# Four passes of a graph network: preparation and passes as one program, first gathers behind the T stores

## The chip, the cores and the metric

The kernel runs on one core of a Trainium2 chip. The metric is device microseconds for one launch. Before the change the median of three runs is 2681.79 us (2678.43 to 2682.31).

## What is computed

A graph network of three layers on 50000 nodes with 256 features, with 25000 edges, then a residual and a layer norm:

```python
h = x @ W_in + b_in
deg = jnp.maximum(segment_sum(ones, dst, n), 1.0)[:, None]
for l in range(3):
    agg = segment_sum(h[src], dst, n) / deg
    h = relu(agg @ W_agg[l] + h @ W_self[l] + b_hid[l])
out = layernorm(x + h @ W_out + b_out)
```

All of it is float32. Weights and activations are split into a high part and a rest, and a product is three products (high by high, high by rest, rest by high).

## The kernel before, in words

The nodes are cut into 131 groups of 384 rows (3 rows to each of 128 partitions). For each layer two tables stand in DRAM: T (`t_tab`, the messages h @ W_agg, a row for each node) and P (`p_tab`, h @ W_self + bias, stored transposed). Each pass makes the tables of one layer from those of the layer before.

- `prepare_constants_and_weights` (lines 158 to 334) loads the weights, folds W_in into layer 0 (line 323), makes the biases (lines 298 to 307, TensorE lines 328 to 334), the split parts of b_out (lines 271 to 276, the spreading DMA of line 211, and line 304), and the edges' buckets and numbers (lines 280 to 293).
- `first_pass_and_buckets` (410) transposes the rows of x (632), splits them on ScalarE (509) and VectorE (537), multiplies (350 for T, 382 for P), and stores T (456) and P (458) from SyncE. Beside it the edges are sorted into 262 buckets of 128 slots: VectorE makes a one-hot (555), TensorE counts (652), VectorE reads the rank (563) and works out the place (575), POOL scatters (491). Two columns of edges go with each group until the 196 columns are done. VectorE splits the weights of layers 1 and 2 (`split_weights`, 579) beside groups 2 and 3.
- `middle_pass` (760) runs twice. POOL copies a group's indices (717 to 720) and gathers two times 128 rows of T (724), four groups ahead. ScalarE (838) and VectorE (887) scale them by the inverse degree and split them. TensorE sums them for each node (932), VectorE adds P (755), ScalarE and VectorE split the result (739, 745), TensorE makes the next T and P (350, 382), ScalarE evacuates them (847, 854) and SyncE stores them (802, 804). In the first of these passes VectorE also makes the inverse degrees (899 to 906) from a table that SyncE loads (781).
- `last_pass` (960) gathers in the same way, but multiplies in float32 without splits (1143, 367), adds x (1094) and norms the rows; SyncE loads x (130) and P (987) and stores the output.

Each of the five functions has a block of its own with a program for each engine. At the end of a block SyncE waits for all stores, and all engines meet at a barrier. The order within an engine is written out by hand: in each step the functions are called in a fixed order, each for a group so many steps ahead, and semaphores carry the dependences. `Steps.run` unrolls the first steps, has a loop in the middle and unrolls the last steps. `load_first_p` (337) loads the first two P groups of the next pass before the barrier. A general path (1165) follows for overfull buckets; it does nothing with these inputs.

Of the kernel before, what the change touches and what calls it, by code (L numbers as in the profile page):

```python
# [30 lines left out]
class Memory:  # L31
    pass
# [125 lines left out]
def prepare_constants_and_weights(nc, m):  # L158
    EK, EFULL, EREST = m.EK, m.EFULL, m.EREST
    with ExitStack() as ctx:  # L160
        def sem(name):
            return ctx.enter_context(nc.semaphore("prep_" + name))

        win_s, w0_s, w_in_s = sem("w_in_in"), sem("layer0_in"), sem("weights_in")
        rows_s, edges_s, first_s = sem("rows_in"), sem("edges_in"), sem("first_constants")
        const_s, dve_s, act_s, pe_s = sem("constants"), sem("dve"), sem("act"), sem("pe")
        parts_s, bo3_s, pads_s = sem("b_out_parts"), sem("b_out_3"), sem("edge_pads")
        bin_s, win_t_s, bias0_s, late_s = sem("b_in_spread"), sem("w_in_transposed"), sem("bias0"), sem("late_rows")
        zeros_s, empty_s = sem("zeros"), sem("empty_slots")
        block = ctx.enter_context(nc.Block())  # L170

        @block.sync
        def _(sp):
            def load_layer(l, sem_):
                sp.dma_start(m.w_f[l][:, :, 0:D],
                             m.w_self[l].rearrange("(c p) n -> p c n", p=P)).then_inc(sem_, 16)
                sp.dma_start(m.w_f[l][:, :, D:WIDE],
                             m.w_agg[l].rearrange("(c p) n -> p c n", p=P)).then_inc(sem_, 16)

            sp.dma_start(m.win_f[:, :, :], m.w_in.rearrange("(c p) n -> p c n", p=P)).then_inc(win_s, 16)  # L180
            load_layer(0, w0_s)
            sp.dma_start(m.brows[0:1, :], m.b_hid.rearrange("(o l) n -> o (l n)", o=1)).then_inc(rows_s, 16)
            sp.dma_start(m.bo_row[0:1, :], m.b_out.rearrange("(o n) -> o n", o=1)).then_inc(rows_s, 16)
            with nc.allow_non_contiguous_dma(reason="256 numbers"):
                sp.dma_start(m.bin_c[:, :], m.b_in.rearrange("(c p) -> p c", p=P)).then_inc(rows_s, 16)
            sp.wait_ge(pads_s, 2)

            for column, array in ((m.tgt_i, m.src), (m.src_i, m.dst)):
                even = EFULL // 16 * 16
# [1399 lines left out]
```

## Time and profile before

| | |
|---|---|
| median of three runs | 2681.79 us |
| the profiled execution, its own time | 2677.73 us |
| its span | 2675.9 us |
| TensorE, VectorE, ScalarE, POOL busy | 97%, 68%, 62%, 52% |
| mean DMA rate over the span | 267 GB/s |

The span goes from the first instruction to the last one. Busy shares are of the whole span; the first pass ends at about 708 us, the second at about 1394, the third at about 2077. TensorE (PE) matmuls overlap in the records: one begins before the end of the last. A row of a timeline gives start, duration, engine and line, and in brackets how long the engine was idle before and what released it. PEclk is the granted TensorE clock, 1.00 being 2.4 GHz.

### The profile page before, as it was taken

The numbers are of one execution on the slowest core, as the hardware profiler recorded it, in microseconds if no ns is written. First come the engines' busy times: TensorE is split into PE (matmuls) and PEld (weight loads), VectorE is DVE, ScalarE is ACT, GpSimd is POOL, SyncE is SP. The second block draws the span as 40 slices with busy tenths as digits, with TensorE's granted clock in tenths as the row PEclk, the third lists the DMA queues.
The fourth block names the chain that finished last, engine by engine and source line by source line (L and its number), as shares of the span: only waits on it lengthen the run. The fifth ranks groups of instructions, "written<-read, shape, count | busy, mean of one in ns | idle before, by whom it ended". The sixth has DMA issues, their size and how long they took to land. (4 is left out here: it accounts for less than half of the span.)

```text
span 2675.9 us, 66795 instructions
## 1 busy us (share of the span) xinstructions
PE 2605.5 (97%) x17970; PEld 2541.5 (95%) x17970; DVE 1816.9 (68%) x5230; ACT 1652.3 (62%) x3411; POOL 1389.7 (52%) x2374
## 2 busy tenths in 40 slices
PE   8999999999899999999989999999999899999997
PEld 7999999999799999999989999999999788889896
DVE  6666666643477777777756666666665577777775
ACT  2333333333366666666656666666666588888887
POOL 3444444400255555555526666666663677677764
PEclk9999999999899999999999999999999899999998
DMA  5666666666588888888867888888887699999997
GB/s 185 224 217 224 218 223 218 224 244 242 196 298 295 297 296 298 296 297 296 293 239 257 270 273 270 268 270 270 270 272 257 226 320 321 312 317 321 315 319 237
DMA packets 292883, 714.83 MB, mean 267 GB/s; under 512 B 53293, under 2 KB 73075, under 8 KB 292835
## 3 DMA queue, kind: packets, MB, share of 16 engines
q1 hardware_dynamic: 248835, 637.19, 66.8%
q0 software_dynamic: 44000, 77.07, 11.2%
q8 instruction: 22, 0.36, 0.1%
q14 instruction: 26, 0.21, 0.0%
HBM read 379.57 MB, written 360.64 MB: 277 GB/s over the span
## 5 line engine op out<-in xcount | busy, mean ns | idle before, releaser
L724 POOL DMA_INDIRECT gath<-t_tab,idx x786 | 831.2, 1057 | 475.1 <-POOL inv L720 226.8
L755 DVE TENSOR_TENSOR v_buf<-ps,in_buf 128x768 f32<-128x768 f32 x393 | 376.0, 957 | 477.9 <-PE ps L932 355.9
L350 PE MATMUL ps<-w_hi,hT_hi 128*128 128x256 f32 x2358 | 679.0, 288 | 0.0
L350 PE MATMUL ps<-w_hi,hT_lo 128*128 128x256 f32 x2358 | 661.4, 280 | 0.0
L350 PE MATMUL ps<-w_lo,hT_hi 128*128 128x256 f32 x2358 | 660.7, 280 | 0.0
L382 PE MATMUL ps<-hT_hi,w_hi 128*128 128x384 f32 x1572 | 529.7, 337 | 0.0
L382 PE MATMUL ps<-hT_hi,w_lo 128*128 128x384 f32 x1572 | 529.5, 337 | 0.0
L382 PE MATMUL ps<-hT_lo,w_hi 128*128 128x384 f32 x1572 | 529.1, 337 | 0.0
L854 ACT ACTIVATE p_out<-ps,bias_c 128x384 f32<-128x384 f32 x524 | 276.4, 579 | 324.3 <-PE ps L382 324.3
L350 PEld LDWEIGHTS ps<-w_lo,hT_hi 128*128 128x128 f32 x2358 | 446.7, 189 | 0.0
L350 PEld LDWEIGHTS ps<-w_hi,hT_hi 128*128 128x128 f32 x2358 | 446.5, 189 | 0.0
L350 PEld LDWEIGHTS ps<-w_hi,hT_lo 128*128 128x128 f32 x2358 | 444.8, 189 | 0.0
L518 ACT ACTIVATE p_out<-ps,bias_c 128x384 f32<-128x384 f32 x262 | 138.3, 579 | 455.6 <-PE ps L382 455.6
L717 POOL COPY idx<-slot_src 128x2 int32 (+1 forms) x393 | 138.2, 352 | 464.0 <-DVE gath_lo L887 237.6
L367 PE MATMUL ps<-wo_f,t_out 128*128 128x256 f32 x1572 | 361.4, 380 | 0.0
L491 POOL DMA_INDIRECT slot_tab<-edge_num,edge_slot x196 | 195.0, 995 | 296.4 <-DVE edge_slot L575 287.1
L367 PEld LDWEIGHTS ps<-wo_f,t_out 128*128 128x128 f32 x1572 | 289.6, 190 | 39.8
L382 PEld LDWEIGHTS ps<-hT_hi,w_hi 128*128 128x128 f32 x1572 | 296.1, 188 | 0.0
L382 PEld LDWEIGHTS ps<-hT_lo,w_hi 128*128 128x128 f32 x1572 | 295.6, 188 | 0.0
L382 PEld LDWEIGHTS ps<-hT_hi,w_lo 128*128 128x128 f32 x1572 | 295.5, 188 | 0.0
L932 PE MATMUL ps<-pick,gath_hi 128*128 128x192 f32 x1048 | 244.6, 273 | 26.2 <-DVE gath_lo L887 26.2
L847 ACT ACTIVATE t_out<-ps 128x768 f32<-128x768 f32 x262 | 213.5, 815 | 76.8 <-PE ps L350 75.7
(130 smaller groups left out, 4617.7 us busy)
## 6 DMA issues: line engine op xcount, KB each, us to landing
t_tab<-t_out SPq DMA_DIRECT2D x393, 384.0 KB, 4.5
p_tab<-p_out SPq DMA_DIRECT2D x393, 384.0 KB, 3.7
in_buf<-p_tab SPq DMA_DIRECT2D x393, 384.0 KB, 5.1
in_buf<-in_x SPq DMA_DIRECT2D x130, 384.0 KB
x_buf<-in_x SPq DMA_DIRECT2D x130, 384.0 KB
out<-p_out SPq DMA_DIRECT2D x130, 384.0 KB
lo_rows<-lo_tab SPq DMA_DIRECT2D x131, 128.0 KB, 5.0
gath<-t_tab,idx POOLq DMA_INDIRECT x786
```

The lines of the kernel that those rows point to most:

```text
L350: last = nc.tensor.matmul(out, h[:, q, c, j * P:(j + 1) * P], w[layer][:, c, D:WIDE], start=n == 0, stop=n == 3 * C - 1)
L367: last = nc.tensor.matmul(m.ps[:, bank + j // 2, (j % 2) * D:(j % 2) * D + D], m.t_out[:, q, c * GROUP + j * P:c * GROUP + (j + 1) * P], m ...
L382: last = nc.tensor.matmul(out, w[layer][:, c, f * P:(f + 1) * P], h[:, q, c, :], start=n == 0, stop=n == 3 * C - 1)
L491: nc.gpsimd.indirect_dma_start(out=m.slot_tab[:, :], out_offset=bass.IndirectOffsetOnAxis(ap=m.edge_slot[:, b:b + 1], axis=0), in_=m.edge_ ...
L518: last = nc.scalar.activation(m.p_out[:, q, f * GROUP:(f + 1) * GROUP], m.ps[:, PT + f, 0:GROUP], ACT.Identity, bias=m.bias_c[:, 0, f:f + 1])
L717: nc.gpsimd.tensor_copy(m.idx[:, s, :], m.slot_src[:, two]).then_inc(self.index_done, 1)
L724: nc.gpsimd.indirect_dma_start(out=m.gath[:, HALVES * s + h, :], out_offset=None, in_=m.t_tab[self.layer - 1][:, :], in_offset=bass.Indire ...
L755: self.nc.vector.tensor_tensor(m.v_buf[:, q, :].rearrange("p (c n) -> p c n", c=C), m.ps[:, bank:bank + C, 0:GROUP], m.in_buf[:, q, :].rea ...
L847: nc.scalar.activation(m.t_out[:, q, :], two_banks(m, T, COLS), ACT.Copy).then_inc(t_evacuated, 1)
L854: last = nc.scalar.activation(m.p_out[:, q, f * GROUP:(f + 1) * GROUP], m.ps[:, PT + f, 0:GROUP], ACT.Identity, bias=m.bias_c[:, layer, f: ...
L932: last = nc.tensor.matmul(half_columns(m, V + c, h), rows[:, q, h, c * P:(c + 1) * P], m.pick[:, q, h, :].rearrange("p (j n) -> p j n", j= ...
```

## The change

All five functions now return a stage with one function for each engine, and `fast_passes` calls them in one block:

```diff
+def fast_passes(nc, m):
+    with ExitStack() as ctx:
+        prep = prepare_constants_and_weights(nc, m, ctx)
+        first = first_pass_and_buckets(nc, m, ctx, prep)
+        second = middle_pass(nc, m, ctx, 1, prep, first)
+        third = middle_pass(nc, m, ctx, 2, prep, second)
+        last = last_pass(nc, m, ctx, prep, third)
+        block = ctx.enter_context(nc.Block())
+        @block.sync
+        def _(sp):
+            prep.sync(sp)
+            first.sync(sp)
+            second.sync(sp)
+            third.sync(sp)
+            last.sync(sp)
...
```

The semaphores `stored` of the first three passes are split into `t_stored` and `p_stored`. The ends of the blocks are replaced by waits at the head of each stage:

```diff
# Gathering.gather
+        if isinstance(place.g, int) and place.g == 0:
+            for q in range(2):
+                pool.wait_ge(self.before.t_stored[q], 16 * ((m.NG + 1 - q) // 2))
# middle_pass, sync
             if layer == 1:
+            sp.wait_ge(before.rows_out, 16 * m.RT)
                 for q in range(2):
                     load_lo(q, q)
-            a.steps.run(sp, step, lead=3)
             for q in range(2):
-                sp.wait_ge(stored[q], 32 * ((m.NG + 1 - q) // 2))
+            sp.wait_ge(before.p_stored[q], 16 * ((NG + 1 - q) // 2))
+        a.steps.run(sp, step, lead=3)
# middle_pass, gpsimd
+        if layer == 1:
+            pool.wait_ge(before.rows_done, 1)
+        else:
+            pool.wait_ge(before.gath_lo_done, NG)
+            pool.wait_ge(before.picked, NG)
# middle_pass, scalar
-                    wait(act, stored[q], 32 * n)
+                wait(act, t_stored[q], 16 * n)
...
                     wait(act, p_multiplied, g + 1)
+                wait(act, p_stored[q], 16 * n)
...
+        act.wait_ge(prep.late_s, 16 * LAYERS)
+        act.wait_ge(before.p_multiplied, NG)
+        for q in range(2):
+            act.wait_ge(before.t_stored[q], 16 * ((NG + 1 - q) // 2))
+            act.wait_ge(before.p_stored[q], 16 * ((NG + 1 - q) // 2))
# middle_pass, vector
+        dve.wait_ge(before.p_multiplied, NG)
# middle_pass, tensor
+        if layer == 1:
+            pe.wait_ge(before.rows_done, 1)
+            pe.wait_ge(prep.w_lo_s, LAYERS)
+        pe.wait_ge(before.t_evacuated, NG)
+        pe.wait_ge(before.p_evacuated, NG)
```

`last_pass` has the same waits; its two first loads of x are issued ahead of SyncE's wait for P, and POOL waits for `p_stored` before it writes `p_out`.

In the preparation the load of x group 0 goes ahead of the small rows and the edges, and that of group 1 ahead of the later weights; winT is copied first on VectorE; the PSUM banks are numbered so that the preparation and the first pass don't share one too early. What the first step needs stays, the rest moves into the first pass:

```diff
# first_pass_and_buckets, gpsimd
+        pool.wait_ge(prep.ready_s, 1)
+        pool.wait_ge(prep.empty_s, 16)
# scalar, evacuate_p and step
+                if isinstance(g, int) and g == 0:
+                    act.wait_ge(prep.bias_c_s, 1)
...
+            if isinstance(i, int) and i == 0:
+                prep.later_weights_hi(act, 1 + r)
# vector, step
                 onehots(i, 2 * r + 3)
                 places(i, 2 * r + 1)
+            if isinstance(i, int) and i == 0 and r == 0:
+                prep.bias_rows(dve)
                 evacuate_t(i, r)
+            if isinstance(i, int) and i == 0 and r == 0:
+                prep.bias_to_columns(dve)
                 if isinstance(i, int) and i == 1:
-                    split_weights(1 + r)
+                prep.later_weights_lo(dve, 1 + r)
+            if isinstance(i, int) and i == 1 and r == 1:
+                prep.b_out_parts(dve)
# tensor, step
                 if isinstance(i, int) and i < 0:
                     transposes(i, r)
+                prep.bias_products(pe)
+                pe.wait_ge(prep.ready_s, 1)
                     return
                 ranks(i, 2 * r)
                 transposes(i, r)
+            if isinstance(i, int) and i == 0 and r == 0:
+                prep.weights_0(pe)
                 messages(i, r)
                 totals(i, 2 * r)
                 ranks(i, 2 * r + 1)
+            if isinstance(i, int) and i == 0 and r == 0:
+                prep.bias_columns(pe)
                 selves(i, r)
                 totals(i, 2 * r + 1)
# sync, between, turn 0, behind the waits for the scatters
+                prep.b_out_spread(sp)
# vector, between, turn 3
+                prep.b_out_rows(dve)
```

`bias_rows` is lines 298 to 301, `bias_products` lines 328 to 330, `bias_columns` lines 331 to 334, `bias_to_columns` lines 305 to 307, `b_out_parts` lines 271 to 276, `b_out_spread` line 211, `b_out_rows` lines 302 to 304 of the kernel before; `weights_0` waits for both parts of the layer 0 weights. `ready_s` is given when `num_f` (line 293) is made. The number of matmuls, gathers, loads and stores is the same.

## Rows read from the trace of the kernel before

**Rows 1.** The page: chain that ended last by line, and DMA issues (us to landing).
```profile
DMA in_buf<-p_tab 4%; PE ps L367 4%; DMA out<-p_out 3%; PE ps L1143 2%; DVE y_buf L1094 1%; ACT square L1038 1%; PE ps L361 1%; ACT p_out L1060 1%; SPq L130 0%; ACT t_out L1052 0%; POOL gath L724 0%; SPq L987 0%; DVEq L39 0%; DVE v_buf L755 0%; DVE pick_f L1082 0%
...
t_tab<-t_out SPq DMA_DIRECT2D x393, 384.0 KB, 4.5
```

**Rows 2.** Waits, whole span: engine, line, waited for: us in total, times, longest.
```profile
DVE junk L563 <- PE ps L652: 95.5, 192, 1.7
...
PE ps L932 <- DVE gath_lo L887: 26.2, 4, 11.3
...
PE ps L1143 <- DMA gath<-t_tab,idx: 9.3, 1, 9.3
```

**Rows 3.** Windows: us, busy PE, PEld, DVE, ACT, POOL, then PEclk, DMA share, GB/s.
```profile
18.00:30.00 12.00, 9.99 (x60) 9.75 (x61) 5.86 (x18) 2.94 (x5) 2.75 (x5) 0.72 0.27 92
30.00:700.00 670.00, 670.00 (x5008) 668.92 (x5007) 415.65 (x1173) 225.28 (x385) 229.78 (x387) 1.00 0.65 226
...
2100.00:2676.00 576.00, 552.45 (x2831) 498.24 (x2829) 423.00 (x1622) 494.70 (x1437) 388.37 (x757) 0.99 0.91 306
...
2080.00:2081.00 1.00, 0.00 (x0) 0.00 (x0) 0.45 (x2) 0.00 (x0) 0.38 (x1) 0.63 0.70 181
```

**Rows 4.** Timeline, seam from the first to the second pass (start, us, what).
```profile
705.53 0.33 SPq L456 DMA_DIRECT2D t_tab<-t_out  x1
...
708.24 0.33 SPq L458 DMA_DIRECT2D p_tab<-p_out  x1
711.02 12.16 SPq L781 DMA_DIRECT2D lo_rows<-lo_tab  x5
...
712.33 1.05 POOL L724 DMA_INDIRECT gath<-t_tab,idx  x1 [0.98 <-POOL lo L718]
...
714.00 0.36 DVE L899 SCALAR_TENSOR_TENSOR junk<-lo_rows,lo,ones_f 128x128 f32<-128x128 f32 x1 [8.50 <-DMA lo_rows<-lo_tab]
...
716.51 0.91 ACT L838 ACTIVATE gath_hi<-gath,inv 128x256 fp32r<-128x256 f32 x2 [8.29 <-DMA gath<-t_tab,idx]
...
718.38 0.53 PE L932 MATMUL ps<-pick,gath_hi 128*128 128x192 f32 x1 [11.26 <-DVE gath_lo L887]
```

**Rows 5.** Timeline, seam from the second to the third pass.
```profile
1390.62 0.33 SPq L802 DMA_DIRECT2D t_tab<-t_out  x1
...
1397.00 1.03 POOL L724 DMA_INDIRECT gath<-t_tab,idx  x1 [0.89 <-POOL inv L720]
...
1402.92 0.53 PE L932 MATMUL ps<-pick,gath_hi 128*128 128x192 f32 x1 [11.08 <-DVE gath_lo L887]
```

**Rows 6.** Timeline, seam from the third to the last pass.
```profile
2074.25 0.33 SPq L802 DMA_DIRECT2D t_tab<-t_out  x1
...
2080.62 1.02 POOL L724 DMA_INDIRECT gath<-t_tab,idx  x1 [0.88 <-POOL inv L720]
...
2084.78 1.62 PE L1143 MATMUL ps<-pick_f,gath 128*128 128x192 f32 x4 [9.32 <-DMA gath<-t_tab,idx]
```

**Rows 7.** DMA issues from 1390 to 1391 us, median us to landing last.
```profile
t_tab<-t_out SPq DMA_DIRECT2D x1, 384.0 KB, 2.3
```

**Rows 8.** Timeline, preparation and first steps.
```profile
6.66 0.68 DVE L263 COPY winT<-ps 128x512 f32<-128x512 f32 x1
...
7.40 5.86 PE L323 MATMUL ps<-w_f,winT 128*128 128x512 f32 x8 [2.62 <-DVE winT L263]
...
13.62 0.36 DVE L293 TENSOR_TENSOR num_f<-e_rest,src_i 128x196 f32<-128x196 f32 x1
...
22.74 0.56 PE L350 MATMUL ps<-w_hi,hT_hi 128*128 128x256 f32 x1
...
26.39 0.34 PE L382 MATMUL ps<-hT_hi,w_hi 128*128 128x384 f32 x1
```

**Rows 9.** Windows of the b_out splits and of bias_rows, columns as in rows 3.
```profile
8.04:9.84 1.80, 1.80 (x3) 0.67 (x2) 1.66 (x7) 0.00 (x0) 0.00 (x0) 1.00 0.94 284
15.63:17.20 1.57, 0.00 (x0) 0.00 (x0) 1.53 (x5) 0.58 (x1) 0.00 (x0) 1.00 0.00 0
```

More of the change, by code:

```diff
@@ new lines, in bias_products, with bias_columns @@
+    def bias_products(pe):
+        t = nc.tensor
+        pe.wait_ge(bin_s, 1)
+        for h in range(C):
+            t.matmul(m.ps[:, B_IN, :], m.bin_b[:, h, :], m.w_f[0][:, h, :], start=h == 0, stop=h == C - 1)
+        pe.wait_ge(rows_s, 48)
+        t.matmul(m.ps[:, B_HID, 0:D], m.ones_f[0:1, :], m.brows[0:1, 0:D], start=True, stop=True).then_inc(pe_s, 1)
+    def bias_columns(pe):
+        pe.wait_ge(bias0_s, 1)
+        for c in range(C):
+            last = nc.tensor.transpose(m.ps[:, B_COL, c * P:(c + 1) * P], m.bias0[:, c * P:(c + 1) * P],
+                                       m.ident[:, :])
+        last.then_inc(pe_s, 1)
@@ new lines, in first_pass_and_buckets, with column @@
+    rank_read, place_done, counted = sem("rank_read"), sem("place_done"), sem("counted")
+    scattered = [sem(f"scattered{e}") for e in range(4)]
+    copied, issue, tables = sem("copied"), sem("issue"), sem("tables")
+    table_in, places_done, table_turned = sem("table_in"), sem("places_done"), sem("table_turned")
+    rows_done, rows_out = sem("rows_done"), sem("rows_out")
+    CHANGE = EK // 4 - 1
+    def column(i, e):
+        k = 4 * i + e
+        if isinstance(k, int) and not 0 <= k < EK:
+            return None
+        return k, e % 4, i + e // 4
@@ L824, in _ @@
[L824 removed]
+            prep.gpsimd(pool)
+            first.gpsimd(pool)
+            second.gpsimd(pool)
+            third.gpsimd(pool)
+            last.gpsimd(pool)
         @block.scalar
         def _(act):
[L828 to L840 removed]
@@ L859, in step @@
-            def step(i, r):
-                split_gathered_hi(i, r)
-                if place := at(i, r, 1):
-                    a.split_hi(act, place, p_multiplied)
-                evacuate_t(i, r)
-                evacuate_p(i, r)
-            a.steps.run(act, step, lead=2)
+            prep.scalar(act)
+            first.scalar(act)
+            second.scalar(act)
+            third.scalar(act)
+            last.scalar(act)
         @block.vector
         def _(dve):
-            v = nc.vector
@@ L908, in step @@
-            def step(i, r):
-                make_pick(i, r)
-                if place := at(i, r, 1):
-                    a.make_v(dve, place, V)
-                split_gathered_lo(i, r)
-                if layer == 1:
-                    invert_degrees(i, r)
-                if place := at(i, r, 1):
-                    a.split_lo(dve, place)
-            a.steps.run(dve, step, lead=3)
+            prep.vector(dve)
+            first.vector(dve)
+            second.vector(dve)
+            third.vector(dve)
@@ L1165, in general_path @@
+            prep.tensor(pe)
+            first.tensor(pe)
+            second.tensor(pe)
+            third.tensor(pe)
+            last.tensor(pe)
 def general_path(nc, m):
```

1481 lines of the change are left out of this document (757 added, 724 removed).

## The prediction

> **What bounds the kernel now.** I read the page first. Its chain of work that ended last is broken up among many short steps; only the DMA steps, 8% of the span, stand out, and all of them belong to the last pass [rows 1]. The waits of TensorE come next: in the whole execution it waits 26.2 us in 4 waits for gathered rows before line 932 (the longest 11.3) and once 9.3 us for a gather before line 1143 [rows 2]. These are the starts of passes 2, 3 and 4. The stage windows say what lies between: in the first pass TensorE is busy for 670.00 of 670 us from 30 us on, in the last pass for 552 of 576 us with the DMA engines at 0.91 [rows 3]. So the first three passes are TensorE's, the last is shared by DMA and TensorE, and what a change of order can win lies at the preparation and at the three seams. A seam that opens earlier moves everything behind it by as much.
>
> **The seams before.** At the first seam the last T store is issued at 705.53 and the last P store at 708.24; behind the barrier the first lo_rows load goes out at 711.02, the first gather at 712.33, ScalarE splits at 716.51 and TensorE starts at 718.38, having been idle for 11.26 us [rows 4]. Second seam: T store 1390.62, gather 1397.00, TensorE 1402.92 [rows 5]. Third: 2074.25, 2080.62 and 2084.78 [rows 6]. From first gather to TensorE it is 6.05, 5.92 and 4.16 us (the last pass has no split). That chain stays; the question is only when it begins.
>
> **Part 1, gathers wait for T alone.** The index copies of the first group no longer stand behind a barrier, so POOL waits at the T semaphores with its indices ready. At the second seam the last T store, with hardly anything else moving, takes 2.3 us from issue to landing [rows 7]. In traffic the median over the execution is 4.5 us [rows 1]. I take 2.3, since each seam's last T store is issued when the loads of rows have run out, and keep 4.5 as the other end. With 0.1 us for the wait, the first gather goes at 1393.0 in place of 1397.00: 4.0 us. At the third seam: 2074.25 + 2.4 = 2076.65 against 2080.62: 4.0 us. Nothing else is later there: the P store at the second seam is issued some 2.3 us behind T (as the 2.7 of the first seam [rows 4]) and so lands near 1395.3, before the gathers do, and it is what ScalarE's new waits on P want. The two x_buf loads of the last pass move ahead of the gathers; before, they had been issued just ahead of them too (DMA share 0.70 in that microsecond [rows 3]), so I charge nothing, at most 0.5.
>
> The Trainium skill (DMA: Bandwidth & Descriptors, the section Anatomy of one DMA, which is of the GpSimd path) puts a DMA at a fixed 2.0 us, most of it the receipt of the write, plus its bytes at 436 GB/s; for these 384 KB that is an estimate of 2.9 us. By it each seam would win 0.6 us less, 1.8 in all; the row has 2.3 us and I stay with the row.
>
> At the first seam another branch decides. The gather could go at 705.53 + 2.4 = 707.95, 4.4 earlier, and its rows would reach ScalarE 4.18 later [rows 4], at 712.1. But ScalarE also wants the inverse degrees. Their load needed 2.98 us from issue to line 899 [rows 4]; SyncE can issue it behind the last P store at 708.6, so line 899 starts at 711.6, and two such instructions of 0.36 and a reciprocal later, at some 712.5, the inverses are there. The last P store's 384 KB stand before it in the same queue, up to 0.5 us more. ScalarE then starts at 712.5 to 713.0 in place of 716.51: 3.5 to 4.0, I take 3.7. **The seams give 3.7 + 4.0 + 4.0 = 11.7 us**; with T landing at 4.5 it would be 11.7 - 6.6 = 5.1.
>
> **Part 2, the start.** Before, the winT copy ran at 6.66, behind the spreading of b_in, and the products of line 323 from 7.40 for 5.86 us; the edge arithmetic ended at 14.0 (line 293), messages of group 0 started at 22.74, and its self product at 26.39 [rows 8]. The products had been idle for 2.62 us, so the transposes had ended at 4.8 [rows 8]. Now winT is copied right then, so the products start near 5.6 and end near 11.5. That needs the layer 0 weights, 768 KB with W_in, and I take them as landed by 5.6; if not, a microsecond goes. VectorE does the column of b_in later, and the edge arithmetic without the b_out splits: those take VectorE from 8.04 to 9.84, 1.8 us [rows 9]. One x tile has been put before the edge loads, 0.4 us of SyncE's issuing. I get num_f at about 13, w_lo at 14.5 and the first one-hots at 15. TensorE meanwhile transposes group 0 (12.9) and makes the bias products (about 15.5), so the transposes of group 1 start at 16.3 and the messages at 17.4, 5.3 us before the old 22.74.
>
> Not all of this is kept. In the first step VectorE now does bias_rows only after the second column's ranks, near 20.9, and these instructions took 1.57 us [rows 9]; until then TensorE stands before bias_columns, from about 19.9 to 22.5. The self product starts at 23.0 in place of 26.39: **3.4 us**. The clock comes in here: the granted clock was 0.72 in 18 to 30 us [rows 3], since TensorE had stood still before the barrier. My 3.4 assumes the upper level, 2.4 GHz. If the 2.6 us stall brings the lower level, 1.2 GHz, the start gives 1.3; if the stall is shorter than I think, up to 5.3. I put **3.0** in the sum. The moved x load, the ready and empty_slots waits of POOL, the later placing of w_hi 1 and 2 on ScalarE (1 us each) cost nothing: ScalarE has several idle microseconds in each group, and POOL only waits for VectorE's places.
>
> **Part 3, what is moved into the first pass.** The five b_out instructions (1.8 us) follow the split of w_2 (1.2 us) in one step. VectorE waits for TensorE's ranks 0.50 us on average before line 563 [rows 2], and it cannot run 3 us late unseen: the evacuation of T comes late once and TensorE waits: **-0.5 us** (bounds 0 and -1.8). The spreading DMA stands on SyncE behind the wait for the scatters, where SyncE waits anyway; b_out_rows, two copies, has many groups until the last pass. Splitting stored into T and P semaphores adds a wait to ScalarE before the P evacuation: the P store of two groups ago was issued more than 8 us before, so it is met. If such a wait took 0.05 us, ScalarE still has idle time in every group.
>
> **Sum:** 11.7 + 3.0 - 0.5 = 14.2 us. Against the profiled execution's own time, 2677.73 us (span 2675.9 and 1.8 around it), that is 2663.5. This execution was 4.1 us faster than the median of the runs shown, 2681.79; against the median it is **2667.6**, and I forecast 2667. One execution differs from the next by some 4 us, so 0.2% (5.4 us) is about what can be told from no change.
>
> **Rivals.**
> - *T lands late (0.15).* Last T store 4.5 us, or the gathers held up by the P store, lo_rows and x_buf traffic that now runs beside them. For it: the median of 393 stores. Against it: the row at the seam itself. The gain is 14.2 - 6.6 = 7.6, time 2674.2.
> - *The clock stays up (0.13).* At the third seam the clock falls only in the microsecond from 2080 [rows 3], some 5 us after TensorE stopped, and the new stall is about 5.3 us. If it ends before the fall, the first groups of the last pass, and the start, run at 2.4 GHz: 3 us at the seam, 2 at the start, and up to 3 if the stall in step 0 vanishes. 17 to 22 us gained, 2660 to 2665. The Trainium skill (TensorE: Matmul & The Clock Gate, Part 1) has the low clock as the state an idle array returns to, and activity as what releases it; by that, a shorter stall can only keep or raise the clock.
> - *The last pass takes it back (0.08 no change, 0.04 slower).* This ends on the other side. The last pass has 8% of the span, 214 us, of the last chain in DMA steps (loads of P and stores of out) [rows 1], at a DMA share of 0.91 [rows 3]. Its groups take turns between steps paced by TensorE and steps paced by these transfers; starting at another phase of the x loads can change their share. If the DMA steps grow by 4 to 9% (9 to 19 us) the gain is gone; from 9% (19.6 us) on the kernel is slower by over 5.4 us. At 12%, 26 us, the time is 2693. For it: nothing slack is left on the DMA engines. Against it: bytes and order are the same once the pass runs.
> That the change would not do what it says I give nothing: the diff leaves one block for all passes, and the waits at each seam can be read in it.
>
> **How the numbers follow.** The forecast has 0.60. Faster by over 0.2%: 0.60 + 0.15 + 0.13 = 0.88; within 0.2%: 0.08; slower: 0.04. The range reaches from the clock case less the spread of the median (2660 - 4) to the late landing plus 3: 2656 to 2677.
>
> **What would show it.** Right: the waits of TensorE for gathered rows at the seams 7.5, 7.1 and 5.3 us, the first gather 2.4 us after the issue of the last T store, ScalarE's first split at the first seam released by the inverses, not by the gather, self product of group 0 at 23. Wrong: a first gather 4.5 us behind the T store, TensorE idle more than 9 us at a seam, a last pass longer than before between its first and last matmul, or an idle TensorE within the first pass after its first groups.

## The result and the profile after

The changed kernel took a median of 2670.61 us (6 runs, 2667.68 to 2672.76) where the kernel before took 2682.05 (6 runs, 2678.43 to 2684.08): a ratio of 0.9958, interval 0.9948 to 0.9968, so **11.4 us faster**. The forecast was 2667, in a range of 2656 to 2677. Its profiled execution took 2668.15 us with a span of 2666.4, which is 9.5 us less than the 2675.9 of before.

First the waits of TensorE, from the waits of the changed kernel (engine, line, waited for: us in total, times, longest). Lines 999 and 1227 are the former 932 and 1143, and the first two rows answer to [rows 2].

```profile
PE ps L999 <- DVE gath_lo L954: 20.5, 4, 8.5
...
PE ps L1227 <- DMA gath<-t_tab,idx: 6.8, 1, 6.8
...
POOL gath L783 <- DMA t_tab<-t_out: 155.6, 3, 131.2
```

The longest wait at line 999 went from 11.3 to 8.5 us, the one at line 1227 from 9.3 to 6.8. The last row is new: POOL now stands at each of the three seams until a T store has landed. The chain that ended last, by line, against [rows 1]:

```profile
PE ps L391 31%; PE ps L423 31%; PE ps L999 9%; DMA out<-p_out 4%; DMA in_buf<-p_tab 4%; PE ps L674 3%; PE ps L408 2%; PE ps L694 2%; DVE y_buf L1178 1%; PE ps L1227 1%; ACT square L1120 1%; ACT p_out L1142 1%; POOL gath L783 1%; ACT t_out L1134 1%; SPq L134 0%
```

It still has 4% and 4% in the last pass's DMA steps (before: 4% and 3%). Most of it now follows TensorE, with 31% each at lines 391 and 423: no barrier breaks it any more. With the barriers back at the seams (e6, below) neither line stands in it.

Now the seams. The timeline of the changed kernel at the first one (start, us, engine, what it did; in brackets its idle time and what ended it) answers to [rows 4]:

```profile
701.46 0.33 SPq L495 DMA_DIRECT2D t_tab<-t_out  x1
...
704.18 0.33 SPq L497 DMA_DIRECT2D p_tab<-p_out  x1
...
704.55 11.75 SPq L839 DMA_DIRECT2D lo_rows<-lo_tab  x5
704.65 1.05 POOL L783 DMA_INDIRECT gath<-t_tab,idx  x1 [131.24 <-DMA t_tab<-t_out]
...
708.53 0.35 DVE L966 SCALAR_TENSOR_TENSOR junk<-lo_rows,lo,ones_f 128x128 f32<-128x128 f32 x1 [7.10 <-DMA lo_rows<-lo_tab]
...
709.48 0.91 ACT L900 ACTIVATE gath_hi<-gath,inv 128x256 fp32r<-128x256 f32 x2 [5.33 <-DVE inv L971]
...
711.56 0.50 PE L999 MATMUL ps<-pick,gath_hi 128*128 128x192 f32 x1 [8.49 <-DVE gath_lo L954]
```

The first gather starts 3.19 us behind the issue of the last T store (before: 6.80), and ScalarE's first split is here released by the inverse degrees of VectorE, no longer by the gather. (In a second execution of the same kernel it was the gather again; see below.) The second seam, against [rows 5]:

```profile
1382.96 0.33 SPq L860 DMA_DIRECT2D t_tab<-t_out  x1
...
1386.05 1.03 POOL L783 DMA_INDIRECT gath<-t_tab,idx  x1 [12.16 <-DMA t_tab<-t_out]
...
1390.25 0.91 ACT L900 ACTIVATE gath_hi<-gath,inv 128x256 fp32r<-128x256 f32 x2 [4.99 <-DMA gath<-t_tab,idx]
...
1392.33 0.50 PE L999 MATMUL ps<-pick,gath_hi 128*128 128x192 f32 x1 [8.16 <-DVE gath_lo L954]
```

And the third, against [rows 6]. Note the two x_buf loads 0.4 us ahead of the gather:

```profile
2064.56 0.33 SPq L860 DMA_DIRECT2D t_tab<-t_out  x1
...
2067.25 0.94 SPq L134 DMA_DIRECT2D x_buf<-in_x  x2
2067.65 1.03 POOL L783 DMA_INDIRECT gath<-t_tab,idx  x1 [12.16 <-DMA t_tab<-t_out]
...
2072.61 2.90 PE L1227 MATMUL ps<-pick_f,gath 128*128 128x192 f32 x8 [6.84 <-DMA gath<-t_tab,idx]
```

The start, with the timeline of the preparation and the first steps, answers to [rows 8]:

```profile
6.55 5.39 PE L344 MATMUL ps<-w_f,winT 128*128 128x512 f32 x8 [1.45 <-DMA w_f<-in_L_gnn_W_agg]
...
12.54 1.88 PE L352 MATMUL ps<-w_f,bin_b 128*128 128x512 f32 x4
12.92 0.36 DVE L282 TENSOR_TENSOR num_f<-e_rest,src_i 128x196 f32<-128x196 f32 x1
...
16.68 0.36 PE L391 MATMUL ps<-w_hi,hT_hi 128*128 128x256 f32 x1
...
21.74 0.44 PE L359 MATMUL ps<-ident,bias 128*128 128x128 f32 x2 [2.45 <-DVE bias L301]
21.94 0.42 PE L423 MATMUL ps<-hT_hi,w_hi 128*128 128x384 f32 x1
```

The messages of group 0 begin at 16.68 instead of 22.74, TensorE then stands 2.45 us before the bias columns, and the first self product is at 21.94 instead of 26.39.

Where the 9.5 us between the two profiled executions came from, stretch by stretch ("seam" is TensorE's wait there):

| stretch | before | after | gain |
|---|---|---|---|
| to the first self product | 26.39 | 21.94 | 4.45 |
| from there to the end of the first pass | 680.73 | 681.13 | -0.40 |
| three seams | 11.26, 11.08, 9.32 | 8.49, 8.16, 6.84 | 2.77 + 2.92 + 2.48 = 8.17 |
| second and third pass | 673.46, 672.54 | 672.61, 673.44 | 0.85 - 0.90 |
| last pass | 591.12 | 593.79 | -2.67 |

The seams gave 8.2 where 11.7 were forecast, the start 4.5 where 3.0 stood in the sum, the first pass lost 0.4 (forecast 0.5), and the last pass took 2.7 that the sum does not have. The experiments ask why, row by row of this table.

### The profile page after: what moved, and what is told of

The parts are those of the page before. It is cut to its first block, busy times and chain, and to the rows that moved or that the text cites. A ratio compares the mean times of both kernels' runs of the same rounds, so it can differ in the third digit from the quotient of the medians.

```text
span 2666.4 us, 67030 instructions
## 1 busy us (share of the span) xinstructions
PE 2604.8 (98%) x17970; PEld 2539.3 (95%) x17970; DVE 1816.1 (68%) x5230; ACT 1651.5 (62%) x3411; POOL 1392.8 (52%) x2374
## 3 DMA queue, kind: packets, MB, share of 16 engines
q0 software_dynamic: 44000, 77.07, 11.3%
## 4 chain that ended last, share of the span: by engine, by line
PE 80%; DMA 8%; issue 3%; ACT 3%; DVE 3%; POOL 1%; SPq 1%; DVEq 0%; POOLq 0%; ACTq 0%
PE ps L391 31%; PE ps L423 31%; PE ps L999 9%; DMA out<-p_out 4%; DMA in_buf<-p_tab 4%; PE ps L674 3%; PE ps L408 2%; PE ps L694 2%; DVE y_buf L1178 1%; PE ps L1227 1%; ACT square L1120 1%; ACT p_out L1142 1%; POOL gath L783 1%; ACT t_out L1134 1%; SPq L134 0%
```

## The experiments

All start from the changed kernel, except b_again, which is the kernel before; a_again is the changed kernel unaltered. Ratios are to the kernel before, run on the same chip. Four kernels (e8, e9, e2, e3) were executed once each: they have no ratio, and only their traces are read. The code is abridged.

### Undoing one half at a time: e6 and e7

e6_seam_barriers brings the barriers back between the passes, but keeps the preparation joined to the first pass:

```diff
-        (all five stages in one block)
+        run([prep, first], stores(first))
+        run([second], stores(second))
+        run([third], stores(third))
+        run([last], nothing)
```

(`run` opens a block; `stores` has SyncE wait for the scatters and for the T and P stores at its end.) e7_prep_barrier has the one barrier behind the preparation alone:

```diff
+        run([prep], loads)
+        run([first, second, third, last], nothing)
```

> The new start, but a barrier behind each of the first three passes, with SyncE waiting for all T and P stores ahead of it, as before the change. Theory A (the gain is the sum of what TensorE waits less at the start and at the three seams): TensorE waits 11.3, 11.1 and 9.3 us at the seams again, so of the 11.4 us won only the start's stays, 4.45 - 0.40 = 4 us: about 2678 us, ratio to the kernel before 0.9985. Rival B (the last pass takes back what the seams win): the time is that of the changed kernel, 2670.6, ratio 0.996.

> The new seams, but a barrier behind the preparation, with SyncE waiting for its stores and late loads; the order of the parts inside is the changed one. Theory A: the barrier falls near 15.4 us, TensorE transposes group 0 and makes the bias products only behind it, and the self product of group 0 starts near 25.5 instead of 21.94: 3.6 us slower than the changed kernel, about 2674.2 us, ratio to the kernel before 0.9971. Rival C (the start gains by the reordered winT copy, not by the missing barrier): self product at 22 to 23, under 1 us slower.

**e6** took 2679.12 us, 0.9993 (0.9984 to 1.0002). From its waits:

```profile
PE ps L999 <- DVE gath_lo L954: 27.2, 4, 11.7
...
PE ps L1227 <- DMA gath<-t_tab,idx: 9.6, 1, 9.6
```

The seams are back at 11.7, 11.6 and 9.6 us. The self product stays early (22.36), and the end of the first pass is at 703.50 as in the changed kernel (703.07). So closing the seams again, by a barrier with the waits for all T and P stores ahead of it, takes away what they had gained (and 1.3 us in all besides, against the kernel before). The interval of the ratio holds both theory A's 0.9985 and 1: that the start's gain is left is read from the trace, the times don't tell it.

**e7** took 2672.09 us, 0.9966 (0.9954 to 0.9978). Its seams are those of the changed kernel (8.36, 8.18, 6.89), its start is the old one: the timeline has the bias products at 16.15, at 3.55 us instead of 1.88, and the self product at 26.29.

```profile
16.15 3.55 PE L352 MATMUL ps<-w_f,bin_b 128*128 128x512 f32 x4
...
26.29 0.52 PE L423 MATMUL ps<-hT_hi,w_hi 128*128 128x384 f32 x1
```

TensorE stands 3.9 us at the barrier, until 15.39, and then works at the lower clock (0.57 granted from 16 to 20 us). With the self product at 26.29 against 26.39 before, all of the start's gain is gone in this trace, and rival C, which had it at 22 to 23, falls. But 1.67 us of it are the lower clock in the bias products alone, which another execution may not have, and this one took 2675.16 us where the median of e7 is 2672.09. In the medians e7 lies only 1.5 us above the changed kernel (theory A: 3.6), with intervals that overlap. So the missing barrier carries the larger part of the start's gain in the trace; how much it carries on average is not shown.

### Which wait counts at the gather: e5

```diff
                 pool.wait_ge(self.before.t_stored[q], 16 * ((m.NG + 1 - q) // 2))
+                pool.wait_ge(self.before.p_stored[q], 16 * ((m.NG + 1 - q) // 2))
```

> No barriers, but the first gathers of each pass wait for the P stores too. Theory A (the clause on T alone carries most of the seams' gain): the first gather starts 0.8 us behind the landing of the last P store, 2.3 to 2.9 us later than in the changed kernel, and TensorE waits some 10.6, 10.5 and 8.9 us at the seams; about 6.5 us slower than the changed kernel, 2677, ratio to the kernel before 0.9982. Rival (the barrier itself cost most of it): TensorE's waits grow by under 1 us each, time within 3 us of the changed kernel.

2677.04 us, 0.9985 (0.9975 to 0.9994). The gather of the second seam and the waits:

```profile
1392.45 1.02 POOL L784 DMA_INDIRECT gath<-t_tab,idx  x1 [14.54 <-DMA p_tab<-p_out]
```

```profile
PE ps L1000 <- DVE gath_lo L955: 25.9, 4, 11.5
...
PE ps L1228 <- DMA gath<-t_tab,idx: 8.9, 1, 8.9
```

Without any barrier, the wait for P alone brings TensorE's waits to 11.50, 10.55 and 8.88 us. That is 3.01, 2.39 and 2.04 more than in the changed kernel, where the seams had gained 2.77, 2.92 and 2.48. So "wait for T alone" is the larger part of the seam's gain. The absence of the barrier by itself is what is left, nothing at the first seam and some 0.5 us at the second and third; read the other way, e6 with its barriers waits 0.21, 1.08 and 0.69 us longer than e5.

### The 0.8 us from T's landing to the gather: e8

T's last store at the second seam lands 2.3 us after issue, as before. From the DMA issues of the changed kernel (KB each, median us to landing), 1383 to 1387 us:

```profile
t_tab<-t_out SPq DMA_DIRECT2D x1, 384.0 KB, 2.3
```

The gather starts 3.09 us after issue. Between the landing and the gather lie 0.8 us that the forecast priced at 0.1. One theory (D) had them as time that POOL needs from any release to an indirect gather; the rival (E) as POOL's two waits, taken in the wrong order or dear by themselves. e8_pool_waits swaps the order at the third seam and adds eight met waits at the second:

```diff
-            for q in range(2):
+            for q in ((1, 0) if self.layer == 3 else (0, 1)):
                 pool.wait_ge(self.before.t_stored[q], 16 * ((m.NG + 1 - q) // 2))
+            if self.layer == 2:
+                (four more rounds of both waits)
```

> The wait of POOL for the T stores, changed in two places of one kernel: at the third seam the semaphore that comes last is waited for last instead of first, and at the second seam eight more waits, all met by then, stand between the wait and the gather. In the changed kernel the first gather starts 3.09 us behind the issue of the last T store, which lands at 2.3. Theory D (about 0.8 us is what POOL needs from any release to an indirect DMA, as the 0.87 us it idles before every group's first gather): the third seam stays at 3.05 to 3.09, the second grows by some 0.2 us, to 3.3. Rival E (each wait instruction costs 0.2 us or more and two of them make the 0.8): the third seam falls to 2.8, the second grows to 4.7 or more.

Second and third seam of e8, from its timeline:

```profile
1385.66 0.33 SPq L864 DMA_DIRECT2D t_tab<-t_out  x1
...
1389.10 1.03 POOL L787 DMA_INDIRECT gath<-t_tab,idx  x1 [12.52 <-issue]
...
2067.50 0.33 SPq L864 DMA_DIRECT2D t_tab<-t_out  x1
...
2070.66 1.03 POOL L787 DMA_INDIRECT gath<-t_tab,idx  x1 [12.23 <-DMA t_tab<-t_out]
```

Eight more waits: 3.44 us in place of 3.09, 0.04 us for each. The order swapped: 3.16, no gain. Theory E falls: neither the order of the waits nor their number makes the 0.8 us. What POOL does in them no run shows. About as much had stood in the trace of before: each first gather there has 0.88 to 0.98 us of idle time, behind POOL's own index instruction rather than a semaphore [rows 4 to 6].

### What runs beside the gathers: e9, e2, e3, e10

At the third seam TensorE starts 4.96 us behind the gather, before 4.16 [rows 6]. Theory F: the x loads, issued 0.4 us ahead, take the gather's share of the DMA engines. e9_x_at_seam2 puts the same two loads at the second seam, where nothing needs them:

```diff
+        else:
+            for g in range(2):
+                load_rows(m, sp, m.x, m.x_buf, g, g, extra_in)
         for q in range(2):
             sp.wait_ge(before.p_stored[q], 16 * ((NG + 1 - q) // 2))
+        if layer == 2:
+            sp.wait_ge(extra_in, 32)
```

(The last pass still issues its own two loads.)

> Two loads of x (384 KB each) are added at the second seam, behind the last P store, as the last pass has them at the third; nothing uses them. Theory F (they share the DMA engines with the first gathers): from first gather to ScalarE's split it takes 5.0 us instead of 4.20, and TensorE waits 8.9 instead of 8.16 us at this seam. Rival (the P store alone slows the gathers at the third seam): no change, 4.2 and 8.2 us.

The second seam of e9:

```profile
1388.34 1.03 POOL L783 DMA_INDIRECT gath<-t_tab,idx  x1 [12.16 <-DMA t_tab<-t_out]
...
1393.38 0.91 ACT L906 ACTIVATE gath_hi<-gath,inv 128x256 fp32r<-128x256 f32 x2 [5.83 <-DMA gath<-t_tab,idx]
...
1395.46 0.50 PE L1005 MATMUL ps<-pick,gath_hi 128*128 128x192 f32 x1 [9.00 <-DVE gath_lo L960]
```

From gather to ScalarE 5.04 us instead of 4.20, and a wait of 9.00 instead of 8.16: the two loads cost 0.84 us here, as the third seam has 0.80 more than before. F holds.

Two cures by moving the loads. e2_x_late puts the x loads behind SyncE's waits for the P stores:

```diff
-        for g in range(2):
-            load_rows(m, sp, m.x, m.x_buf, g, g, x_in[g])
         for q in range(2):
             sp.wait_ge(before.p_stored[q], 16 * ((NG + 1 - q) // 2))
+        for g in range(2):
+            load_rows(m, sp, m.x, m.x_buf, g, g, x_in[g])
```

> At the third seam the two x loads are issued behind SyncE's wait for the P stores, so some 2.6 us later, behind the first gathers. Theory F: first gather to TensorE 4.2 to 4.4 us instead of 4.96, TensorE waits 6.1 to 6.3 instead of 6.84 us; the x rows are wanted only by the residual of group 0, 13 us later. Rival: the wait stays at 6.8.

It made the seam worse, 7.47 us instead of 6.84:

```profile
2069.44 1.02 POOL L783 DMA_INDIRECT gath<-t_tab,idx  x1 [12.17 <-DMA t_tab<-t_out]
...
2070.98 0.82 SPq L134 DMA_DIRECT2D x_buf<-in_x  x2
...
2075.02 2.90 PE L1227 MATMUL ps<-pick_f,gath 128*128 128x192 f32 x8 [7.47 <-DMA gath<-t_tab,idx]
```

The loads now go out at 2070.98, 0.2 us behind the issue of the second gather, which the matmuls need as well; gather to TensorE became 5.58 us.

e3_lo_early does the like for the first seam: the two lo_rows loads go out from the first pass's SyncE step of group NG - 4, some 13 us before the seam, instead of at the head of the second pass.

```diff
 sp.dma_start(columns_of(m.p_tab[0], g), m.p_out[:, q, :]).then_inc(p_stored[q], 16)
+if isinstance(g, int) and g == m.NG - 4:
+    m.early_lo(sp)
```

> SyncE issues the first two loads of lo_rows beside the stores of group 127 in the first pass, not behind the last P store. Theory G (at the first seam the inverse degrees decide, since their load waits behind the P store): line 966 runs within a microsecond of the end of the first pass, ScalarE's split is released by the gather, 4.2 us behind it instead of 4.83, and TensorE waits 7.9 us instead of 8.49. Rival (the gather itself is slowed as much by the P store): ScalarE still splits 4.8 us behind the gather, now waiting for the DMA.

It missed too, with a wait of 8.81 us (8.25 to 8.49 in the seven traces whose first seam is that of the changed kernel):

```profile
706.84 1.05 POOL L785 DMA_INDIRECT gath<-t_tab,idx  x1 [131.24 <-DMA t_tab<-t_out]
708.20 1.02 POOL L785 DMA_INDIRECT gath<-t_tab,idx  x1 [0.31 <-issue]
...
708.70 6.02 SPq L839 DMA_DIRECT2D lo_rows<-lo_tab  x2
...
711.99 0.91 ACT L904 ACTIVATE gath_hi<-gath,inv 128x256 fp32r<-128x256 f32 x2 [5.64 <-DMA gath<-t_tab,idx]
```

The inverses were ready, as intended, and ScalarE was released by the gather. But the gather took 5.15 us, since the next lo_rows loads, free to go once VectorE has read the first, went out at 708.70, right upon the second gather. Both misses have one form, and it became theory H: a load may stand well before the last stores or behind the landing of the gathers, but not between. The rival (I) was that the last P store, which also runs then, is what delays the gathers. e10_loads_early puts both pairs of loads ahead of the last stores, and lets SyncE wait for the first gathers before it loads more lo_rows; it also moves the b_out splits from step 1 to the step behind the last column of edges, and their spreading DMA one turn later (the early lo_rows loads are those of e3, and `early_x` issues the two x loads):

```diff
+                if layer == LAYERS - 1 and isinstance(g, int) and g == NG - 4:
+                    m.early_x(sp)
...
+        if layer == 1:
+            for h in range(HALVES):
+                sp.wait_ge(m.gathered[h], 16)
...
-            if isinstance(i, int) and i == 1 and r == 1:
+            if isinstance(i, int) and i == CHANGE + 1 and r == 0:
                 prep.b_out_parts(dve)
```

> Three places at once, each with its own reading. At the first seam the first two lo_rows loads go beside group 127's stores, and the third waits until the first two gathers have landed; at the third seam both x loads go beside group 127's stores; the b_out splits move to the group after the last column of edges. Theory H (what slows a gather at a seam is a load issued between the first gather and its landing, and the P store ahead of it costs nothing): gather to ScalarE's split 4.2 us at the first seam and gather to TensorE 4.2 us at the third, TensorE waits 7.9, 8.2 and 6.1 us; with the b_out splits away TensorE wins 0.4 us near 42 us. In all 0.6 + 0.7 + 0.4 = 1.7 us against the changed kernel, about 2669, ratio to the kernel before 0.9952. Rival I (the P store slows the gathers of the first seam, as the look with the early lo_rows could be read too): the first seam stays at 4.8 or more and only the third gains.

2668.04 us, 0.9949 (0.9935 to 0.9962). First and third seam:

```profile
704.92 1.04 POOL L786 DMA_INDIRECT gath<-t_tab,idx  x1 [131.24 <-DMA t_tab<-t_out]
...
709.17 0.91 ACT L910 ACTIVATE gath_hi<-gath,inv 128x256 fp32r<-128x256 f32 x2 [4.75 <-DMA gath<-t_tab,idx]
...
711.26 0.50 PE L1009 MATMUL ps<-pick,gath_hi 128*128 128x192 f32 x1 [7.92 <-DVE gath_lo L964]
...
2070.61 2.90 PE L1240 MATMUL ps<-pick_f,gath 128*128 128x192 f32 x8 [6.24 <-DMA gath<-t_tab,idx]
```

The waits are 7.92, 8.11 and 6.24: 0.57 less at the first seam and 0.60 at the third than in the changed kernel's first trace, nothing at the second, which had no loads. Over all traces with those two seams unaltered the waits are 8.25 to 8.49 and 6.78 to 6.95, so the gain is 0.3 to 0.6 and 0.5 to 0.7. Gather to ScalarE is 4.25 us at the first seam, gather to TensorE 4.36 at the third, with the P store issued 0.47 and 0.76 us ahead of the gather; before it was 4.18 and 4.16 without one. So the P store costs at most 0.1 to 0.2, and rival I falls. The b_out move shows in the windows from 36 to 50 us (us, busy PE, PEld, DVE, ACT, POOL, PEclk, DMA share, GB/s). The changed kernel and e10:

```profile
36.00:50.00 14.00, 13.96 (x105) 13.76 (x105) 12.13 (x37) 4.27 (x8) 7.76 (x12) 1.00 0.64 223
```

```profile
36.00:50.00 14.00, 14.00 (x109) 14.00 (x107) 11.07 (x32) 4.85 (x9) 8.38 (x12) 1.00 0.70 232
```

TensorE is busy for all 14 us there; in the ten traces that have the b_out splits in step 1 it is 13.95 or 13.96. The counts, 109 against 105, say less: without e10's move they go from 102 to 107. From the self product to the end of the first pass e10 needs 680.84 us and c_best, which has the same move, 680.83, where the changed kernel, e1, e5 and e6 need 681.13 or 681.14: 0.3 us.

### The stall before the bias columns: e1

```diff
             places(i, 2 * r)
+            if isinstance(i, int) and i == 0 and r == 0:
+                prep.bias_rows(dve)
             split_lo(i, r)
...
             places(i, 2 * r + 1)
-            if isinstance(i, int) and i == 0 and r == 0:
-                prep.bias_rows(dve)
             evacuate_t(i, r)
```

> bias_rows on VectorE moves ahead of split_lo of group 1, into its idle 1.1 us, instead of behind the ranks of the second column. Theory A: TensorE's wait of 2.45 us before the bias transposes goes, the self product of group 0 starts near 19.7 instead of 21.94, and the kernel is 2.2 us faster than the changed one (ratio to the kernel before 0.995). Rival (the wait moves: evacuation of T or of P of group 0, or the ranks of the second column, come late and TensorE stands there): the self product is early but TensorE idles within the next group, and under 0.7 us is won.

2666.95 us, 0.9944 (0.9930 to 0.9957). The 2.45 us wait is gone from the list, and in the timeline the first self product is at 19.78, 2.2 us earlier than in the changed kernel:

```profile
19.78 0.42 PE L423 MATMUL ps<-hT_hi,w_hi 128*128 128x384 f32 x1
```

No other idle time takes its place: from here to the end of the first pass it needs 681.13 us, as the changed kernel does. The intervals of the two kernels' ratios overlap, so the landmark shows this gain and the times do not.

### How much one execution says: a_again, b_again and the best version

c_best is e1 and e10 together.

> The changed kernel once more, unaltered, beside the two others. Theory A: 11 to 12 us faster than the kernel before (ratio 0.9957), TensorE waits 8.4, 8.2 and 6.8 us at the seams and the self product of group 0 starts at 22, give or take 0.5. Rival (the seams' lengths are chance of one execution): they differ by over 0.5 us from the first trace.

> The kernel before once more, unaltered, for a second look at its last pass. From TensorE's first matmul of the last pass to the end it took 591.1 us in the first trace, the least of all traces; in the ten traces of kernels with the new order it takes 592.6 to 596.5. Theory J (chance of one execution): here it takes 593 to 596 us, and the span is some 2679. Rival (the new order makes the last pass longer by some 3 us): it takes 591 again.

> The kernel of e10 with bias_rows ahead of split_lo as well. By theories A and H: self product of group 0 at 19.8, waits of TensorE 7.9, 8.2 and 6.1 us; 2.2 + 1.7 = 3.9 us faster than the changed kernel, some 2666.7, ratio to the kernel before 0.9943. Rival (the last pass sets its own end by the DMA engines and takes part of it back): ratio 0.9955 or more, no better than the changed kernel.

| kernel | median us (range) | ratio (interval) | seams | self product | last pass |
|---|---|---|---|---|---|
| b_again | 2682.04 (2676.5 to 2684.47) | 1.0004 (0.9993 to 1.0016) | 11.24, 11.09, 9.26 | 25.83 | 596.5 |
| a_again | 2668.85 (2666.9 to 2670.59) | 0.9950 (0.9936 to 0.9964) | 8.38, 8.16, 6.95 | 23.30 | 592.6 |
| c_best | 2665.79 (2665.02 to 2667.97) | 0.9938 (0.9925 to 0.9952) | 7.93, 8.16, 6.19 | 21.38 | 596.5 |

The seams of a kernel repeat within 0.11 us, so they can be read from one trace to that accuracy. What releases ScalarE at the first seam does not repeat. In a_again it is the gather:

```profile
712.08 0.91 ACT L900 ACTIVATE gath_hi<-gath,inv 128x256 fp32r<-128x256 f32 x2 [5.22 <-DMA gath<-t_tab,idx]
```

That is 4.72 us behind the gather's start, where the first trace has 4.83 and the inverses. Of the seven traces with this seam unaltered five name the inverses (4.58 to 4.83) and two the gather (4.71 and 4.72): the two branches end close together, and both are late against the 4.18 of before.

Two larger things do not repeat. The last pass of the kernel before took 591.1 us in its first trace and 596.5 in the second, at the same seams; in the twelve traces of the changed kernel and its variants it took 592.6 to 596.5. The 2.7 us that the last pass seemed to take back lie within that. The other is the start. The window from 16 to 20 us of the changed kernel, its first trace and then a_again (columns as above):

```profile
16.00:20.00 4.00, 3.21 (x26) 3.03 (x26) 2.29 (x9) 0.81 (x1) 1.38 (x2) 1.00 0.32 98
```

```profile
16.00:20.00 4.00, 4.00 (x24) 4.00 (x22) 1.30 (x3) 0.81 (x1) 1.42 (x3) 0.57 0.36 98
```

At a granted clock of 1.00 (2.4 GHz throughout) the first had 26 matmuls in 3.21 busy us and reached the self product at 21.94; at 0.57, with most of the stretch at 1.2 GHz, the second needed all 4 us for 24 and reached it at 23.30, a miss of the 22 give or take 0.5 that was expected. c_best had 0.58 there, where e1 had 1.00, and its self product came at 21.38 in place of e1's 19.78, a miss as well.

The clock can fall a second time, behind the stall before the bias columns. The window from 22 to 26 us, the first trace and then a_again:

```profile
22.00:26.00 4.00, 4.00 (x31) 4.00 (x30) 1.70 (x8) 1.70 (x3) 0.21 (x2) 1.00 0.27 103
```

```profile
22.00:26.00 4.00, 3.04 (x10) 3.04 (x11) 2.05 (x7) 0.00 (x0) 1.18 (x2) 0.61 0.25 98
```

At 0.61 a_again did 10 matmuls where the first trace has 31. From its self product to the end of the first pass it took 682.48 us instead of 681.13, and the pass ended at 705.78 instead of 703.07, so 2.7 us later. Nine traces have this stall (2.38 to 2.45 us of waiting) and no barrier behind the preparation. In four of them (the first, e5, e6, e10) the granted clock stayed at 1.00 from 22 to 26 us, and the stretch took 680.84 to 681.14 us; in the other five (a_again, e2, e3, e8, e9) it fell, and the stretch took 682.40 to 682.70. In these nine the first pass ended between 703.07 and 705.84, on average at 704.47; in the two traces of the kernel before it ended at 707.12 and 706.57. The average gain up to there is 2.4 us, not the 4.05 of the first trace. What decides whether the clock falls is not shown. e1 and c_best have no stall, and their clock did not fall there; if that held in every execution, e1 would be worth more than its 2.2 us, but two traces don't show it.

c_best is the fastest kernel of the study, in the same session 3.1 us below the changed kernel's median (2665.79 against 2668.85), with ranges (up to 2667.97, from 2666.9) and intervals that overlap. The landmarks carry it more firmly than the times: 0.45 + 0.76 us at the seams against a_again, and 1.9 us at the start.

## Why the prediction was right, and where its sizes were off

**The outcome.** Faster with 0.88, and so it was; 11.4 us in the medians, where the sum said 14.2. What was named as the cause held: with the barriers back at the seams the trace keeps only the start's gain (e6), and a wait for P put back without a barrier loses most of the seams' (e5). Over the traces the account is 8.2 us from the seams and 2.4 on average up to the end of the first pass, 10.6 together, beside 11.4 in the medians. The sizes were off as follows; that the forecast of 2667 was nevertheless met by the first execution (2668.15) was in part luck, since its start had the better of two clock levels.

**"T lands 2.3 us after issue": right.** 2.3 again. The estimate of 2.9 us by the Trainium skill (DMA: Bandwidth & Descriptors, Anatomy of one DMA) was not met by this store from SyncE; the gain per seam that it would have given, 3.4, is nearer to the 2.5 to 2.9 measured, but for another reason. One sum of the prediction was wrong here: a T landing at 4.5 us would take 2.2 us from the second and the third seam, but not from the first, where the inverses decide. There the gather would go at 710.13 and ScalarE start at 714.31, 1.5 us lost of the 3.7. So that case is 5.9 us and not 6.6, and the 1.8 us worked out from 2.9 has the same slip.

**"With 0.1 us for the wait": the term that failed.** The first gather came 3.19, 3.09 and 3.09 us behind the T store, not 2.4. From the landing of the store to the start of the gather it is 0.8 us, not 0.1, and neither the order nor the number of POOL's waits makes it (e8). That is 0.7 us a seam at the second and third; at the first the load of the inverses decides as well. The rows that priced it were before me: the gathers of before started 0.88 to 0.98 us behind the instruction that released them [rows 4 to 6]. I priced the wait, and not what POOL does after it.

**"The two x_buf loads: I charge nothing, at most 0.5": failed.** From gather to TensorE 4.96 us, not 4.16. Moving the loads away gives back 0.6 (e10), and adding them elsewhere costs 0.84 (e9). The argument that they had been issued just ahead of the gathers before as well did not compare how far ahead. From the timeline of the kernel before:

```profile
2079.30 0.82 SPq L130 DMA_DIRECT2D x_buf<-in_x  x2
```

That is 1.3 us ahead of the gather [rows 6], here it is 0.4. In e5 the gather goes out 3.1 us behind the same loads, and there it is 4.29 us from gather to TensorE.

**"The inverses decide at the first seam": half right, at the wrong price.** ScalarE was released by them in the first trace, as forecast, but by the gather in a_again: the two branches end close together, since the gather was late too, 4.72 us to ScalarE instead of 4.18. But the lo_rows load, issued 3.09 us behind the T store as forecast (3.07), needed 3.98 us to line 966, not 2.98, since now the P store and the gathers ran beside it. The larger part is the P store's: in e5 the gathers begin only 3.0 us behind this load, and it still needs 3.76. I had allowed 0 to 0.5 for the P store ahead in the queue; the loads lost 1.0 to line 966 (0.8 in the median from issue to landing of the first three, 3.8 against 3.0).

**The chain from ScalarE to TensorE: a term I had not seen.** It was 1.87 us before and is 2.08 at both seams with a split, 0.2 us each. TensorE's weight load starts that much later behind VectorE's last split (at the second seam 0.23 us behind its end, before 0.05). e6 has the same 0.23, so it is not the missing barrier; the cause stays open.

These terms close the account. First seam: 3.7 forecast, 0.7 to the loads (the 1.0 less some 0.3 that the 3.7 allowed) and 0.2 to that chain, 2.8; measured 2.77. Second: 4.0 less 0.7 (POOL), 0.2 (gather to ScalarE) and 0.2 (chain), 2.9; measured 2.92. Third: 4.0 less 0.7 and 0.8, 2.5; measured 2.48.

**The start: 3.0 in the sum, 4.45 in the trace.** The course was as written: the bias products earlier, num_f at 12.92 (forecast 13), a stall before the bias columns of 2.45 us (2.6), ended at 21.74 (22.5). The products began at 6.55 rather than 5.6, for the reason that I had named as a risk, weights that had not landed. The messages came at 16.68, 0.7 earlier than my 17.4. I had put 3.4 for the upper clock and 1.3 in case the stall brings the lower one, and taken a value between. Both came. In the first trace the clock stayed up: 4.45. In a_again it was low before the self product, which leaves 3.1 there, and low again behind the stall, which takes 1.35 more: 1.7. The nine traces give 2.4 us up to the end of the first pass, b_out included, where the sum had 3.0 - 0.5 = 2.5. So the start was priced rightly as a mean of two clock levels, and the 4.45 of the first trace is its upper case.

**"b_out: -0.5": right.** 0.40 us where the clock stays up (681.13 against 680.73, and 680.74 in b_again), and 0.3 of it come back when the five instructions move (e10).

**The rivals.** T did not land late. The clock did not stay up at the seams: the granted clock was at 0.50 from 1389 and from 2069 us on, 3.3 and 3.6 us before TensorE went on. The 5 us that I had read from its stop to the fall at the third seam are no constant of this kernel: at the second seam of the same trace the clock fell between 1394 and 1395, 2.2 to 3.2 us after the stop at 1391.84, a stretch that the prediction leaves out. The last pass was longer in the first trace, which I had named as a sign of being wrong, but it is not one: two traces of the kernel before differ by more (591.1 and 596.5). Its rival keeps the small chance that it had; a cost below some 4 us could not be told from this spread. Of the other signs, the waits came at 8.49, 8.16 and 6.84 us instead of 7.5, 7.1 and 5.3, and the self product at 21.94 and 23.30 around the forecast 23.

## What to carry to other kernels

Read the distance from a release to the start of the released instruction on the very engine that will wait, before a semaphore in place of a barrier is priced; for an indirect gather on POOL it was 0.8 us. Where a gather is on the path that sets the end, issue the loads of the next stage well ahead of the last stores or behind the gather's landing; loads moved some 2 us later (4.6 behind the T store in place of 2.7) fell onto the second gather and cost more than where they had stood. Place one-off chores by the idle time that the consumer shows: moving five instructions of VectorE forward in one step removed a 2.45 us stall. And read a start from several executions: this one was worth 4.05 us in the first trace and 2.4 on average over nine.

## What the runs showed of the hardware

- A 384 KB store issued 0.5 to 0.8 us before a gather costs it at most 0.2 us; two x loads issued 0.4 us before it, or 0.2 us behind the second gather, cost 0.6 and 1.2 us (4.96 and 5.58 us from gather to TensorE, against 4.36 in e10); in e9 the same loads cost 0.84.
- From the landing of a store that POOL waits for to the start of its indirect gather it was 0.8 us at the second and third seam (3.09 us behind the issue of a store that landed at 2.3).
- A wait of POOL on a semaphore that has long been met costs 0.04 us (eight of them: 3.44 against 3.09 us).
- The same kernel on two executions had a granted clock of 1.00 and of 0.57 from 16 to 20 us, which is 1.4 us at the first self product (21.94 and 23.30). Behind the same 2.45 us stall it stayed at 1.00 in one and fell to 0.61 (22 to 26 us) in the other; together that is 2.7 us at the end of the first pass (703.07 and 705.78).
